# Moving the key and value projections of a pipelined attention and mixture-of-experts layer to another place in TensorE's order

### What is the reference?

```python
# cross attention
Q = (layernorm(x) @ w_q)
K = (key_value @ w_k)                      # 256 x 64
V = (key_value @ w_v)                      # 256 x 64
K = rope(K); Q = rope(Q)
probs = softmax(where(mask, Q @ K.T / 4, min))
x = x + (probs @ V) @ w_out
# feed-forward part, on layernorm(x)
xc = silu(pw_w @ depthwise_conv(x) + pw_b)
x1 = x + xc
rw = top2_softmax(x1 @ router_w + router_b)
combined = sum_e rw[e] * silu(x1 @ expert_w[e] + expert_b[e])
h = rmsnorm(x1 + combined @ out_w + out_b)
x = x + h + gelu(h @ ff_down_w + b) @ ff_up_w + b
```

### What was edited?

The projections become a function, `keys_values(n, h)`. Batch 0 is projected in the first body as before. Every other batch is projected one body earlier than before, behind the transposes of the maxima of batch b and ahead of the pointwise matmuls of batch b-1. Nothing changes in the lists of the other engines.

```diff
+            def keys_values(n, h):
+
+                wait(pe, f"ctx_in{h}", 8 * (n - h) + 16)
+                wait(pe, "v_ready", n)
+                wait(pe, "rope_k_step", 3 * n)
+                for k in range(NK):
+                    t.matmul(e_bank[0][:, 0:T], wk[:, k], ctxin[:, h, k], start=(k == 0), stop=(k == NK - 1))
+                for kt in range(NT):
+                    at = e_bank[0][:, T + kt * 64:T + (kt + 1) * 64]
+                    for k in range(NK):
+                        last = t.matmul(at, ctxin[:, h, k, kt * P:(kt + 1) * P], wv[:, k], start=(k == 0),
+                                        stop=(k == NK - 1))
+                last.then_inc(S["kv_mm"], 1)
+
             def body(b, p):
...
                 if isinstance(b, int) and b == -1:
                     wait(pe, "xn_ready", 2)
                     transposes(g_bank[0], xn, "xT_mm")
-                if Fr:
-                    wait(pe, f"ctx_in{o}", 8 * (n - o) + 16)
-                    if isinstance(n, int) and n == 0:
-                        pe.wait_ge(S["wk_in"], 32)
-                    if M3:
-                        wait(pe, "ys_ready", CHUNKS * m3 + 7)
-                    wait(pe, "v_ready", n)
-                    wait(pe, "rope_k_step", 3 * n)
-                    for k in range(NK):
-                        t.matmul(e_bank[0][:, 0:T], wk[:, k], ctxin[:, o, k], start=(k == 0), stop=(k == NK - 1))
-                    for kt in range(NT):
-                        at = e_bank[0][:, T + kt * 64:T + (kt + 1) * 64]
-                        for k in range(NK):
-                            last = t.matmul(at, ctxin[:, o, k, kt * P:(kt + 1) * P], wv[:, k], start=(k == 0),
-                                            stop=(k == NK - 1))
-                    last.then_inc(S["kv_mm"], 1)
+                    pe.wait_ge(S["wk_in"], 32)
+                    keys_values(0, 0)
                 if M1:
                     wait(pe, "o_ready", 2 * m1 + 2)
                     wait(pe, "exp_ready", CHUNKS * m1 + 8)
...
                     for q in range(NT):
                         last = t.transpose(g_bank[1].bitcast(BF16)[:, q * P:(q + 1) * P], mx_t[:, q], ident_b)
                     last.then_inc(S["mT_mm"], 1)
+                if live(b + 2):
+                    if M2:
+                        wait(pe, "ys_ready", CHUNKS * m2 + 7)
+                    keys_values(b + 2, p)
                 if M1:
                     wait(pe, "cv_lo_ready", m1 + 1)
                     wait(pe, "tap_ready", 2 * m1 + 2)
```

### What did one profiled run look like?

How to read it: one execution, slowest core, us unless ns; L and a number is a source line. 1 busy time by engine, 2 the same in 40 slices (tenths; PEclk the granted TensorE clock), 3 DMA queues, 4 the chain that set the end, 5 groups by cost and what they waited for, 6 DMA issues and landing times.

```text
span 901.0 us, 13771 instructions
## 1 busy us (share of the span) xinstructions
PE 701.8 (78%) x4226; PEld 476.7 (53%) x4226; DVE 580.5 (64%) x1232; ACT 414.8 (46%) x646; POOL 213.4 (24%) x360
## 2 busy tenths in 40 slices
PE   2033859797978889797979797888979797979784
PEld 1021426475655647474746565564747375656653
DVE  4964455868584857677586858485767768473631
ACT  1031444463647354545546363636454554646331
POOL 0021022232323132131323232323223132212211
PEclk9665859999999999999999999999999998999875
DMA  6045040403030402213040404031221203000000
GB/s 213 23 68 81 11 70 9 73 14 64 17 68 26 65 30 45 47 32 60 20 72 12 57 23 67 24 60 32 44 48 34 35 21 49 13 13 12 1 13 12
DMA packets 47306, 37.77 MB, mean 42 GB/s; under 512 B 6079, under 2 KB 38245, under 8 KB 47141
## 3 DMA queue, kind: packets, MB, share of 16 engines
q1 hardware_dynamic: 47272, 37.35, 22.0%
HBM read 17.00 MB, written 4.21 MB: 24 GB/s over the span
## 4 chain that ended last, share of the span: by engine, by line
PE 42%; DVE 26%; issue 14%; ACT 6%; DMA 5%; POOL 3%; SPq 2%; DVEq 1%; ACTq 0%; POOLq 0%
DVE mx L682 9%; PE e L914 5%; DMA q_stack<-mT 5%; PE g L979 5%; PE e L916 5%; PE e L915 5%; PE sc L964 4%; ACT work L472 3%; DVE work L698 2%; PE e L919 2%; DVE work L701 2%; DVE work L839 2%; PE g L925 2%; PE g L914 2%; PE g L916 2%
## 5 line engine op out<-in xcount | busy, mean ns | idle before, releaser
L465 ACT ACTIVATE work<-e 128x512 f32<-128x512 f32 x128 | 73.3, 594 | 184.5 <-PE e L919 137.5
L682 DVE TENSOR_REDUCE mx<-sc 128x4 f32<-128x1024 f32 x128 | 151.5, 1213 | 9.6 <-PE sc L947 9.6
L472 ACT ACTIVATE work<-sc 128x1024 f32<-128x1024 f32 x128 | 124.2, 1027 | 21.3 <-PE sc L964 21.0
L947 PE MATMUL sc<-k_stack,q_stack 97*128 97x256 bf16 x512 | 84.2, 291 | 51.7 <-DVE mx L682 45.9
L914 PE MATMUL e<-w_hi,u_hi 128*128 128x512 f32 x256 | 116.7, 456 | 0.0
L964 PE MATMUL sc<-q_stack,k_stack 100*128 100x512 bf16 x256 | 76.6, 417 | 48.8 <-DMA q_stack<-mT 38.6
L916 PE MATMUL e<-w_hi,u_lo 128*128 128x512 f32 x256 | 104.3, 407 | 0.0
L915 PE MATMUL e<-w_lo,u_hi 128*128 128x512 f32 x256 | 103.3, 403 | 0.0
L701 DVE SCALAR_TENSOR_TENSOR work<-work,rw 128x256 f32<-128x256 f32 x224 | 93.6, 481 | 5.0 <-ACT work L465 5.0
L947 PEld LDWEIGHTS sc<-k_stack,q_stack 97*128 97x128 bf16 x512 | 46.5, 102 | 78.5 <-DVE mx L682 62.1
L674 DVE TENSOR_TENSOR hT_lo<-e,hT_hi 128x512 fp32r<-128x512 f32 x32 | 22.1, 691 | 83.6 <-ACT hT_hi L476 83.6
(11 more groups left out here) (174 smaller groups left out, 1564.6 us busy)
## 6 DMA issues: line engine op xcount, KB each, us to landing
q_stack<-qk_t SPq DMA_DIRECT2D x192, 64.0 KB
xin<-in_x_tok SPq DMA_DIRECT2D x16, 256.0 KB, 2.7
ctxin<-in_ctx_T SPq DMA_DIRECT2D x16, 256.0 KB, 2.9
xres<-in_x_tok SPq DMA_DIRECT2D x16, 256.0 KB, 5.2
out_y<-work SPq DMA_DIRECT2D x16, 256.0 KB, 2.0
k_stack<-qk_t SPq DMA_DIRECT2D x96, 32.0 KB
work<-in_w_experts SPq DMA_DIRECT2D x1, 2048.0 KB, 9.9
rope_q<-in_rope_q SPq DMA_DIRECT2D x1, 512.0 KB, 4.0
```

The costliest lines, as they stand in the source:

```text
L465: s.activation(ys[:, e % 4].rearrange("p a d -> p (a d)"), e_bank[e % 2], ACT.Silu).then_inc(S["ys_ready"], 1)
L472: s.activation(probs[:, r % 2, 2 * (c % 2):2 * (c % 2) + 2].rearrange("p g n -> p (g n)"), sc[c % 2], ACT.Exp).then_inc(S["exp_ready"], 1)
L682: v.tensor_reduce(mx[:, q, R * g:R * g + R], sc[(c + 1) % 2].rearrange("p (r n) -> p r n", r=R), axis=AX.X, op=ALU.max).then_inc(S["max_re ...
L947: last = t.matmul(sc[(c + 1) % 2][:, r * T:(r + 1) * T], q_stack[0:S_ROWS, p, R * g + r, q * P:(q + 1) * P], k_stack[0:S_ROWS, p, g], star ...
```

### How fast was the old version?

| | before |
|---|---|
| median of 3 runs | 904.67 us |
| the profiled execution | 902.81 us |
| span of its trace | 901.0 us |
| TensorE matmul busy | 701.8 us (78%) |
| VectorE busy | 580.5 us (64%) |
| ScalarE busy | 414.8 us (46%) |
| GpSimd busy | 213.4 us (24%) |
| mean granted TensorE clock | 0.914 of full speed |
| chain that ended last: TensorE / VectorE / issue / ScalarE / DMA | 42% / 26% / 14% / 6% / 5% |

### What was predicted before the run?

No one engine was taken to bound a body; TensorE, VectorE, ScalarE and the DMA of the maxima take turns. Thirteen bodies losing 1.2 us net, 15.6 us trimmed to 14 us, gave 918.5 us, range 907 to 926 us.

### Faster or slower?

Change in run time: +3.7%.

The changed kernel takes 935.33 us (median of 4 runs, 930.06 to 938.06), the kernel before 904.59 us beside it; the ratio is 1.0366 with a 95% interval of 1.0331 to 1.0401. It is slower by 31 us.

The account below looks back on a forecast made before the run.

Parts of the forecast that it names:

- the head gains about 0.1 us a body: Head of a body: without the projections, transposes start about 0.1 us earlier, not 1.7 us, as they need VectorE's copy.
- the block fits into the gap before the transposed scores: New place: the projections' 1.70 us fit TensorE's 1.85 us gap, so the transposed scores still start near 470.3.
- the first Exp comes 1.3 us late: ScalarE: Silu moves from 468.52 to 470.2, the table load ends about 472.35; 0.4 us slack used, 1.3 us lost.
- The sum: Thirteen bodies each lose about 1.3 us and gain 0.1 us: 15.6 us, made 14 us for bodies with more slack.
- nothing behind the Exp takes the delay in: From Exp through probabilities times values and the rest of the body, nothing was seen to absorb the 1.3 us.
- The strongest way to the other side: VectorE's or GpSimd's work absorbs the late Exp; earlier rope returns 0.4 us in 14 bodies: about 899 us; faster 0.10.

### Why was the prediction wrong?

The direction was right and the size was not: 918.5 us was forecast, with a range up to 926 us, and 935.3 us was measured.

**The main cause of the outcome** is the order on TensorE. The projections stand ahead of the pointwise matmuls, and ScalarE can't load the table for Exp until it has done the Silu of their result. With the same work in the same gap, but behind the pointwise matmuls, the kernel took 895.0 us against 935.3 us; over the 12 middle bodies 20.6 us of that lie ahead of the first Exp and 13.6 us between it and the first square. Moved work is not needed for such a loss: with the projections left at the head and only an idle wait of 1.3 to 1.8 us put ahead of the pointwise matmuls, the kernel took 937.4 us, though more of that loss is low clock. In the changed kernel the stretch from the copy of the maxima to the first Exp grew by 20.9 us over the 12 middle bodies.

**That the head gains about 0.1 us a body was right.** The transposes still wait for VectorE's copy of the attention output, TensorE idles 1.46 us there, and the 12 bodies gained 1.4 us at the head.

**That the block fits into the gap before the transposed scores was right.** They start 3.31 us after the copy of the maxima and started 3.26 us after it before.

**That the first Exp comes 1.3 us late was right in kind and too small.** It came 4.0 us after the copy before; of the ten bodies at full clock it comes 5.5 to 5.6 us after it in seven and 5.0 to 5.4 us in three, so mostly 1.5 to 1.6 us late. I took the block's 1.70 us from the head. At its new place the pointwise matmuls start 2.10 us behind the transposes of the maxima, where it was 0.10 us before, so the Silu is 2.0 us late. Of this 0.33 us passes between the start of the transposes and the first projection, and the projections take 1.77 us. The sum had 13 x 1.3 = 17 us for this and took some 2 us off for bodies with more slack. It measured 20.9 us over 12 bodies and 2.4 us in the thirteenth, 23 us. Some 3.5 us of that is low clock in two bodies, so that about 20 us are lateness.

**That nothing behind the Exp takes the delay in was right.** At full clock the stretch from the first Exp to the first square takes 6.3 to 6.4 us in both kernels, and the rest of the 12 bodies is only 2.0 us shorter, 1.4 us of it at the head.

**The sum had no term for TensorE's clock, and this is the step that failed.** It added up only 13 bodies, each 1.3 us late and 0.1 us gained, so every matmul behind the late Exp was taken to last as long as before. But TensorE's granted clock fell in more bodies. In one of them it had idled 1.83 us from 537.36, as it waited for the Exp, and from 540.7 to 544.4 it was granted 0.57 on average, so most of that time at 1.2 GHz. The stretch from the Exp to the squares then takes 7.5 to 7.9 us, in one body 9.4 us, and not 6.4 us; this came in 8 of 12 bodies where it was 4 of 12, and costs 8.8 us in all. Another body lost 2.9 us to the low clock before its Exp, which started 8.4 us after the copy. That the low stretches behind the Exp hang on the idle was shown, not only argued: with the idle of the changed kernel filled by a repeat of the projections, no such stretch was left and it took 923.8 us, 11 us less, while the stretch to the Exp stayed (69.0 us after 68.7 us). That time lies inside the range. By the traces, the 30 us between the two kernels are about 20 us of lateness and 12 us of low clock (8.8 us behind the Exp, 3.5 us ahead of it), less 2 us gained in the rest of the body.

The Trainium skill says in "TensorE: Matmul & The Clock Gate", Part 1, that the throttled clock is the default and that activity releases it; the two kernels whose idle was filled with matmuls agree, with no low second stretch in either. The same page advises, in the section Why this matters for your kernels, to leave no idle gaps of more than about 3 us between bursts of matmuls. Here filling gaps of 1.8 us was already worth 11 us, so the measurement decides.

**The strongest way to the other side did not come.** It was that later work takes the delay in and an earlier rope gives back 0.4 us a body. VectorE did begin the rope of the keys right behind its copy, but the way to the first scores got only 0.1 us shorter.

**What stays open:** which bodies get a low stretch. The changed kernel and the one before idle about as long in single gaps (1.8 and 1.9 us) at different points of the body, and have 8 and 4 of them. I can say that filling the gap removes them in both, not why the gap at the later point brings more. The low clock in the part of the body ahead of the Exp comes and goes in several of the kernels, and no run isolated it.

### What carries over to other kernels?

A gap of an engine is only free for work that nobody behind it waits for. Before work is put into a gap, ask what stands behind it on the same engine and who waits for that: here one block further back was worth 40 us. When a delay leaves TensorE idle somewhere else, count what the low clock costs too, and see whether the moved work could stand in just the gap where it idles.

### What did the runs show of the hardware that was not expected?

- Matmuls whose result nobody uses, 1.7 us of them in each of 14 bodies, made the kernel before faster by 0.7% (0.9900 to 0.9961), as no stretch behind the first Exp was then at the low clock.
- An added idle wait of 1.3 to 1.8 us a body on TensorE, with no work added or moved, cost 3.6 to 4.5%, about 35 us. The late Exp at full clock accounts for at most about 12 x 1.1 = 13 us of them.
- A table load of ScalarE takes 1.28 us, and the Exp starts 0.02 us behind it, in the changed kernel at 538.12. In the Trainium skill, "ScalarE: Activation LUTs", section What ACT_TABLE_LOAD costs, gives about 1,283 ns for the load, with which the trace agrees, and about 1,380 ns more for a drain at each switch of sets. That does not show here: the load starts 0.02 us after the Silu ends at 536.80, and the Exp follows it, so the measurement decides.
